# Two mixture layers: an order of single engines' parts, silu results kept in PSUM, the router margin folded into the weights

### Which function is being tuned?

```python
def _L0_ffn_ref(x, conv_w, Wq, Wk, Wv, Wg, router_w, Wout):
    x_prev = jnp.pad(x, ((0, 0), (1, 0), (0, 0)))[:, :l]
    x = jax.nn.silu(x_prev * conv_w[:, 0] + x * conv_w[:, 1])
    q = jax.nn.silu(x @ Wq)
    k = x @ Wk
    v = x @ Wv
    g = x @ Wg
    ...
    logits = jnp.einsum('bhld,hdr->bhlr', v, router_w)
    scores = jax.nn.softmax(logits, axis=-1)
    onehot = jax.nn.one_hot(jnp.argmax(scores, axis=-1), RATIO, dtype=scores.dtype)
    masked_scores = scores * onehot
    masked_ind = onehot
    sum_ind = jnp.cumsum(masked_ind, axis=2)
    norm = jnp.where(sum_ind > 0, 1.0 / jnp.maximum(sum_ind, 1.0), 0.0)[..., None]
    q_exp = q[:, :, :, None, :] * masked_scores[..., None] * norm
    k_exp = k[:, :, :, None, :] * masked_ind[..., None]
    ...
    qk = jnp.einsum('bhld,bhmd->bhlm', q_exp, k_exp) * HDK ** (-0.5)
    qk = qk * mask
    o = jnp.einsum('bhlm,bhmd->bhld', qk, v)
    mu = jnp.mean(o, axis=-1, keepdims=True)
    var = jnp.var(o, axis=-1, keepdims=True)
    o = (o - mu) / jnp.sqrt(var + EPS)
    out = jax.nn.silu(g) * o.reshape(b, l, d)
    out = out @ Wout
...
scores = jnp.einsum('bhnd,bhmd->bhnm', qf, kf) * scale    # attention B, scale = 1/sqrt(192)
```

### What does the change do?

- MIX_ORDER now lists the part of one engine at a time: each old step is broken into the shares of its engines (xn_act, xn_dve, norm, tap, conv, silu, low, gates, gate_silu, kv, v, qk, sign, count, prob, coef, weigh, first, total, square, gated, variance, root, invert, scale, turn, y_high, y_low, out, x), and the lists of both mixtures are new. The waits guarding shared buffers are stated where they were implied by the order.
- The silu of the convolution is written to the PSUM bank of the transposes; ScalarE copies its high part from there, and VectorE, not GpSimd, takes the low part m_C_lo. The bank stays held until then.
- The two logit columns of each head are replaced by their difference, made once from the router's product weights on VectorE (m_logit, before on ScalarE). The gates product is 400 columns wide where it was 416, and the copy of the logits 16 where it was 32. The subtraction, the negation and the maximum of each chunk go; tanh takes the signed margin, and its absolute value is taken afterwards.
- The scale of attention B leaves GpSimd's treatment of the weights and goes into the scale operand of the masked maximum on VectorE, which was -1.0.

```diff
@@ -32,7 +32,7 @@
 SCALE_B = float(NOPE + ROPE) ** -0.5
 
 MIX_LOGIT = MIX_DK + MIX_DV
-MIX_K = MIX_LOGIT + 2 * MIX_H
+MIX_K = MIX_LOGIT + MIX_H
...
@@ -47,32 +47,45 @@
 
 MIX_ORDER = {
     0: (
-        ("norm", 0), ("conv0", 0), ("conv1", 0), ("norm", 1), ("gates", 0), ("conv0", 1), ("kv0", 0),
-        ("qk0", 0), ("conv1", 1), ("between", 0), ("kv1", 0), ("qk1", 0), ("route", 0), ("kv2", 0), ("kv3", 0),
-        ("qk3", 0), ("qk2", 0), ("sums", 0), ("gates", 1), ("norm", 2), ("coef", 0), ("route", 1), ("kv0", 1),
-        ("products", 0), ("conv0", 2), ("conv1", 2), ("kv1", 1), ("qk0", 1), ("kv2", 1), ("qk1", 1), ("kv3", 1),
-        ("total", 0), ("norm", 3), ("qk2", 1), ("qk3", 1), ("variance", 0), ("sums", 1), ("gates", 2),
-        ("scale", 0), ("coef", 1), ("conv0", 3), ("kv0", 2), ("qk0", 2), ("products", 1), ("turn", 0),
-        ("kv1", 2), ("conv1", 3), ("kv2", 2), ("qk1", 2), ("total", 1), ("qk2", 2), ("kv3", 2), ("route", 2),
-        ("qk3", 2), ("sums", 2), ("between", 1), ("gates", 3), ("variance", 1), ("coef", 2), ("kv0", 3),
-        ("qk0", 3), ("scale", 1), ("products", 2), ("out", 0), ("kv1", 3), ("qk1", 3), ("turn", 1), ("kv2", 3),
-        ("kv3", 3), ("total", 2), ("qk3", 3), ("qk2", 3), ("route", 3), ("sums", 3), ("between", 2),
-        ("variance", 2), ("coef", 3), ("scale", 2), ("out", 1), ("products", 3), ("turn", 2), ("total", 3),
-        ("variance", 3), ("scale", 3), ("out", 2), ("between", 3), ("turn", 3), ("out", 3),
+        "xn_act 0", "xn_dve 0", "norm 0", "norm 1", "tap 0", "conv0 0", "xn_act 1", "silu1 0", "conv1 0",
+        "silu0 0", "tap 1", "xn_dve 1", "xn_act 2", "low0 0", "gates 0", "low1 0", "conv0 1", "silu0 1",
+        "gate_silu 0", "silu1 1", "xn_dve 2", "conv1 1", "sign 0", "kv0 0", "low0 1", "low1 1", "count 0",
+        "v0 0", "between 0", "v3 0", "qk3 0", "kv3 0", "qk0 0", "qk1 0", "qk2 0", "weigh 0", "gated 0", "v2 0",
+        "kv2 0", "kv1 0", "v1 0", "prob 0", "gate_silu 1", "gates 1", "sums 0", "norm 2", "coef 0", "kv0 1",
+        "conv0 2", "tap 2", "v0 1", "first 0", "prob 1", "conv1 2", "xn_dve 3", "kv2 1", "silu0 2", "v2 1",
+        "qk0 1", "silu1 2", "low0 2", "total 0", "v3 1", "qk2 1", "low1 2", "qk1 1", "variance 0", "kv3 1",
+        "sign 1", "xn_act 3", "kv1 1", "square 0", "qk3 1", "root 0", "v1 1", "scale 0", "count 1",
+        "gate_silu 2", "norm 3", "weigh 1", "tap 3", "gates 2", "kv0 2", "invert 0", "sums 1", "coef 1", "v0 2",
+        "silu0 3", "qk0 2", "gated 1", "conv0 3", "first 1", "v2 2", "turn 0", "conv1 3", "qk2 2", "prob 2",
+        "low0 3", "low1 3", "sign 2", "qk3 2", "kv2 2", "total 1", "silu1 3", "v3 2", "kv3 2", "kv1 2",
+        "y_low 0", "between 1", "gates 3", "kv1 3", "y_high 0", "qk1 2", "v1 2", "sums 2", "square 1",
+        "gate_silu 3", "count 2", "variance 1", "kv0 3", "coef 2", "out 0", "sign 3", "v0 3", "kv2 3",
+        "first 2", "root 1", "invert 1", "v1 3", "qk1 3", "scale 1", "x 0", "y_high 1", "y_low 1", "turn 1",
+        "v3 3", "qk0 3", "weigh 2", "total 2", "count 3", "gated 2", "variance 2", "kv3 3", "invert 2", "qk3 3",
+        "between 2", "square 2", "out 1", "qk2 3", "turn 2", "scale 2", "sums 3", "v2 3", "prob 3", "coef 3",
+        "out 2", "root 2", "y_high 2", "first 3", "square 3", "weigh 3", "root 3", "x 1", "total 3", "y_low 2",
+        "variance 3", "invert 3", "gated 3", "scale 3", "x 2", "between 3", "turn 3", "y_low 3", "out 3",
...
+        "silu0 0", "low0 0", "silu1 0", "tap 1", "low1 0", "conv0 1", "norm 1", "silu0 1", "conv1 1", "sign 0",
+        "silu1 1", "qk0 0", "gates 0", "kv0 0", "gate_silu 0", "v2 0", "kv2 0", "kv3 0", "v0 0", "kv1 0",
...
+        "prob 0", "count 0", "low1 1", "xn_act 2", "v3 0", "gated 0", "v1 0", "qk2 0", "low0 1", "xn_dve 2",
+        "gates 1", "gate_silu 1", "kv0 1", "tap 2", "qk1 0", "prob 1", "qk3 0", "sums 0", "coef 0", "silu0 2",
+        "norm 2", "qk0 1", "v0 1", "first 0", "conv0 2", "total 0", "v1 1", "square 0", "conv1 2", "silu1 2",
+        "kv1 1", "low0 2", "qk1 1", "xn_act 3", "variance 0", "kv2 1", "kv3 1", "sign 1", "scale 0", "root 0",
+        "turn 0", "low1 2", "xn_dve 3", "norm 3", "invert 0", "v3 1", "gates 2", "v2 1", "tap 3", "kv0 2",
+        "kv1 2", "qk2 1", "kv2 2", "qk3 1", "sums 1", "out 0", "count 1", "y_high 0", "gate_silu 2", "v0 2",
+        "coef 1", "square 1", "silu1 3", "weigh 1", "y_low 0", "v2 2", "first 1", "qk0 2", "total 1", "silu0 3",
+        "conv1 3", "v3 2", "conv0 3", "variance 1", "sign 2", "qk1 2", "low1 3", "count 2", "low0 3", "kv3 2",
+        "v1 2", "root 1", "x 0", "gates 3", "gated 1", "invert 1", "prob 2", "qk2 2", "scale 1", "qk3 2",
+        "gate_silu 3", "weigh 2", "turn 1", "sums 2", "y_high 1", "gated 2", "coef 2", "y_low 1", "first 2",
+        "kv0 3", "out 1", "qk0 3", "sign 3", "total 2", "square 2", "variance 2", "qk2 3", "prob 3", "kv2 3",
+        "v3 3", "qk3 3", "count 3", "invert 2", "qk1 3", "kv3 3", "v2 3", "sums 3", "scale 2", "x 1", "v0 3",
+        "root 2", "kv1 3", "turn 2", "weigh 3", "out 2", "coef 3", "y_low 2", "first 3", "x 2", "total 3",
+        "v1 3", "variance 3", "y_high 2", "square 3", "gated 3", "invert 3", "root 3", "turn 3", "out 3",
+        "y_low 3", "scale 3", "y_high 3", "x 3",
     ),
...
@@ -201,15 +222,9 @@
     do("a_end")
 
 
+    do("rstd", 0, NT)
     do("m_begin", 0)
-    do("rstd", 0, NT)
-    for name, c in MIX_ORDER[0]:
-        if name == "between":
-            do("b_weights", c)
-        elif name == "total":
-            do("m_total", 0, c)
-        else:
-            do("m_" + name, 0, c)
...
@@ -631,55 +656,69 @@
                     take(("m_v", *k, m_), ring("cols", (4, 5, 6, 7)), v_kept, *k, m_)
                     kv_made.expect("k", *k, m_)
                 kv_made.expect("v", *k, m_)
...
@@ -1183,12 +1225,6 @@
                     q.wait_ge(*valued.after(n))
                     e.activation(Z_hi[:, u % 2, hh, :], bank[kb][:, :], ACT.Identity,
                                  bias=bias[:, 2, h:h + 1]).then_inc(z_high.next(n), 1)
-                elif step == "m_logit":
-                    (w,) = k
-                    kb = bank_of[(step, w)][0]
-                    q.wait_ge(*logit_made.after(w))
-                    copy(mix_cols(raw, MIX_LOGIT, MIX_K),
-                         bank[kb][:, 0:KT * 32].rearrange("p (f n) -> p f n", f=KT)).then_inc(logit_kept.next(w), 1)
...
@@ -1216,34 +1252,39 @@
                         last = e.activation(xn[:, l, :], X[:, t, :], ACT.Identity, bias=M["shift"][:, t:t + 1],
                                             scale=rstd[:, t:t + 1])
                     last.then_inc(half_act.next(w, c), 1)
+                elif step == "m_tap":
+                    w, c = k
                     for f in range(KT):
-                        kb = bank_of[(step, w, c, f)][0]
+                        kb = bank_of[("m_norm", w, c, f)][0]
                         if c:
-                            q.wait_ge(*c_low.after(w, c - 1, f))
+                            q.wait_ge(*silued.after(w, c - 1, f))
                         q.wait_ge(*mix_turned.after(w, c, f))
                         e.activation(M["conv"][:, f, :], bank[kb][:, :], ACT.Copy,
                                      scale=conv_sb[:, f, 1:2]).then_inc(tapped.next(w, c, f), 1)
-                elif step in ("m_conv0", "m_conv1"):
-                    w, c = k
-                    f, conv = int(step[-1]), M["conv"]
+                elif step in ("m_silu0", "m_silu1"):
+                    w, c = k
+                    f = int(step[-1])
+                    kb = bank_of[("m_norm", w, c, f)][0]
+                    q.wait_ge(*convolved.after(w, c, f))
+                    e.activation(bank[kb][:, :], M["conv"][:, f, :], ACT.Silu).then_inc(silued.next(w, c, f), 1)
                     if c >= 3:
-                        q.wait_ge(*kv_made.after("v", w, c - 3, 3))
-                    q.wait_ge(*convolved.after(w, c, f))
-                    e.activation(conv[:, f, :], conv[:, f, :], ACT.Silu).then_inc(silued.next(w, c, f), 1)
+                        q.wait_ge(*gates_made.after(w, c - 3, 3))
+                        for m_ in range(BATCH):
+                            q.wait_ge(*kv_made.after("v", w, c - 3, m_))
                     q.wait_ge(*silued.after(w, c, f))
-                    copy(M["C_hi"][:, c % 3, f, :], conv[:, f, :]).then_inc(c_high.next(w, c, f), 1)
-                elif step == "m_gates":
+                    copy(M["C_hi"][:, c % 3, f, :], bank[kb][:, :]).then_inc(c_high.next(w, c, f), 1)
+                elif step == "m_gate_silu":
                     w, c = k
                     r = c % 2
                     for l in range(BATCH):
-                        kb = bank_of[(step, w, c, l)][0]
+                        kb = bank_of[("m_gates", w, c, l)][0]
                         if c >= 2:
                             q.wait_ge(*gate_done.after(w, c - 2))
                         q.wait_ge(*gates_made.after(w, c, l))
```

(158 more changed lines are left out.)

150 lines of the change are left out of this document (81 added, 69 removed), and 2 rows, old and new, of the table MIX_ORDER.

### Where does the old version spend its time?

How to read it: one execution, slowest core, us unless ns; L and a number is a source line. 1 busy time by engine, 2 the same in 40 slices (tenths; PEclk the granted TensorE clock), 3 DMA queues, 4 the chain that set the end, 5 groups by cost and what they waited for, 6 DMA issues and landing times.

```text
span 1397.6 us, 23500 instructions
## 1 busy us (share of the span) xinstructions
PE 1250.7 (89%) x8000; PEld 1082.2 (77%) x8000; DVE 1008.1 (72%) x2884; ACT 885.6 (63%) x2451; POOL 673.8 (48%) x704
## 2 busy tenths in 40 slices
PE   5899999999999999999966756999989989997785
PEld 4789999999999999999866754777777667775784
DVE  5766666666666666667738967788788868885696
ACT  3666666666666666666555415678678768775661
POOL 1734435253443534324437744466556546774453
PEclk8999999999999999999988979999999999999896
DMA  4000000000000000100021120000000000000001
GB/s 138 15 17 1 31 1 31 1 1 31 1 31 1 31 1 1 31 1 1 1 68 38 38 91 1 1 1 1 1 1 1 1 1 2 1 1 1 1 16 46
DMA packets 16631, 23.88 MB, mean 17 GB/s; under 512 B 5888, under 2 KB 13440, under 8 KB 15616
## 3 DMA queue, kind: packets, MB, share of 16 engines
q1 hardware_dynamic: 16512, 22.37, 5.1%
HBM read 20.27 MB, written 2.10 MB: 16 GB/s over the span
## 4 chain that ended last, share of the span: by engine, by line
PE 59%; DVE 22%; ACT 12%; POOL 3%; issue 3%; DMA 0%; POOLq 0%; DVEq 0%; ACTq 0%
PE bank L838 15%; PE bank L839 15%; PE bank L840 15%; PE bank L849 6%; PE bank L1083 4%; ACT b_probs L1158 4%; DVE bank L1437 3%; DVE m_oo L1600 2%; DVE b_qr L1692 2%; DVE stats L1359 2%; DVE b_Ul L1371 1%; DVE OP_lo L1371 1%; ACT b_Qh L1106 1%; PE bank L844 1%; ACT b_PT L1106 1%
## 5 line engine op out<-in xcount | busy, mean ns | idle before, releaser
L1766 POOL TENSOR_TENSOR a_probs<-a_probs,a_rinv 128x128 f32<-128x128 f32 (+3 forms) x256 | 184.7, 722 | 394.4 <-DVE a_rinv L1444 394.3
L1437 DVE CUSTOM_DVE_ANT_0 bank<-bank,mask 128x128 f32<-128x128 f32 (+3 forms) x512 | 249.6, 488 | 9.2 <-PE bank L840 7.2
L1158 ACT ACTIVATE a_probs<-bank,a_negmax 128x128 f32<-128x128 f32 (+3 forms) x256 | 135.4, 529 | 163.2 <-DVE a_negmax L1437 163.2
L1766 POOL TENSOR_TENSOR b_probs<-b_probs,b_rinv 128x256 f32<-128x256 f32 (+2 forms) x192 | 167.1, 877 | 132.3 <-DVE b_rinv L1444 125.8
L1158 ACT ACTIVATE b_probs<-bank,b_negmax 128x128 f32<-128x128 f32 (+3 forms) x256 | 134.9, 527 | 69.2 <-DVE b_negmax L1437 68.6
L849 PE MATMUL bank<-ident_f,b_probs 128*128 128x128 f32 x640 | 118.2, 283 | 20.0 <-ACT b_PT L1106 19.1
L1371 DVE TENSOR_TENSOR a_PTl<-bank,a_PTh 128x384 fp32r<-128x384 f32 (+2 forms) x256 | 115.9, 454 | 9.1 <-ACT a_PTh L1106 0.5
L1106 ACT ACTIVATE a_PTh<-bank 128x384 fp32r<-128x384 f32 (+2 forms) x256 | 105.3, 411 | 26.2 <-PE bank L849 25.7
L1106 ACT ACTIVATE b_PT<-bank 128x128 f32<-128x128 f32 (+3 forms) x256 | 110.9, 434 | 12.0 <-PE bank L849 11.9
L849 PE MATMUL bank<-ident_f,a_probs 128*128 128x128 f32 x640 | 111.7, 273 | 6.7 <-DVE a_PTl L1371 6.6
L1868 POOL TENSOR_TENSOR b_qr<-b_qr,b_qt 64x512 f32<-64x512 f32 x64 | 82.1, 1282 | 61.0 <-DVE b_qr L1692 59.8
(11 more groups left out here) (192 smaller groups left out, 4177.3 us busy)
## 6 DMA issues: line engine op xcount, KB each, us to landing
raw<-wa SPq DMA_DIRECT2D x7, 1024.0 KB, 4.8
X<-x SPq DMA_DIRECT2D x4, 512.0 KB, 7.0
b_wo<-wout_b SPq DMA_DIRECT2D x4, 512.0 KB, 4.5
out<-X SPq DMA_DIRECT2D x16, 128.0 KB, 1.8
raw<-wa SPq DMA_DIRECT2D x4, 256.0 KB, 5.5
b_qbt<-wqb_t SPq DMA_DIRECT2D x8, 128.0 KB, 2.6
b_wqraw<-wqb_pe SPq DMA_DIRECT2D x8, 128.0 KB, 4.7
raw<-wmix SPq DMA_DIRECT2D x2, 384.0 KB, 4.2
```

The source lines that it names most:

```text
L1158: e.activation(probs[:, n % 2, i, 0:cols], bank[kb][:, 0:cols], ACT.Exp, bias=negmax[:, n % 8, i:i + 1], scale=-1.0, accum_out=rowsum[:, n ...
L1437: e.tensor_tensor_reduce(s_ap, s_ap, mask[:, SEQ - cols:SEQ], (-SCALE_A, -1.0)[w], 3.0e38, ALU.add, ALU.min, (a_negmax, b_negmax)[w][:, n ...
L1766: e.tensor_tensor(pr, pr, (a_rinv, b_rinv)[w][:, n % 8, i:i + 1].to_broadcast([P, cols]), ALU.mult).then_inc(normed[w].next(n, i), 1)
```

### How fast was the old version?

| | before |
|---|---|
| time, median of 3 runs | 1398.6 us (1398.45 to 1399.16) |
| the profiled execution | 1399.35 us, span 1397.6 us |
| TensorE matmul | 1250.7 us (89%) |
| TensorE weight load | 1082.2 us (77%) |
| VectorE | 1008.1 us (72%) |
| ScalarE | 885.6 us (63%) |
| GpSimd | 673.8 us (48%) |

### What was expected?

The prediction took VectorE to set the pace in both mixtures. 5.1 us for the scalings, less 3.8 for the low parts, plus 8 for the order gave 9.3 us faster, 1389.3 us; range 1377 to 1400 us, 8 times in 10.

### Faster or slower?

About level: a run takes 0.45% less time than it did.

The changed kernel takes 1392.45 us (median of 5, 1391.37 to 1393.14) where the kernel before takes 1398.6 us (1398.15 to 1399.16). The ratio is 0.9955, with a 95% interval of 0.994 to 0.9969: faster by 6.15 us, or 0.45%. The profiled execution has a span of 1390.6 us, 7.0 us under the 1397.6 us of before.

What follows compares the result with a forecast made beforehand.

Steps and rivals of the forecast that it cites:

- VectorE sets the pace in both mixtures.: Both mixtures: VectorE taken as busiest engine, 104.16 of 148 us and 81.66 of 114 us, more than TensorE.
- The scalings give back 5.1 us.: First mixture, GpSimd's chain: removing two scalings of attention B's weights, 2.78 and 2.35 us, credited with 5.1 us.
- The low parts cost VectorE 1.9 us net in each mixture.: Each mixture: eight low parts add 5.5 us to VectorE, dropped subtractions save 3.6 us; 3.8 us cost in all.
- The order fills a tenth of the idle time, 8 us.: Both mixtures: parts of neighbouring chunks fill a tenth of VectorE's 76 idle us, 8 us back.
- The margin's move is too small to count.: Router margin, moved to VectorE: claimed too small to count, so given no size.
- The strongest way to the other side: Mixtures: sixteen low parts (11 us) exposed on VectorE, 5.1 us saved on GpSimd; 6 us slower, 1404.5 us; slower given 0.10.

### Why was the prediction right in direction and near in size, and wrong in its parts?

The forecast was 9.3 us faster, to 1389.3 us; measured were 6.15 us, to 1392.45 us, from 1398.6 us. That the sum came out near is luck: the first mixture gained more than forecast, for the most part in a way for which the forecast had no term, and that covers steps that failed.

The main cause of the measured gain is in the first mixture, which shrank from 121.0 to 107.3 us. Before, GpSimd's queue held a low part of chunk 1 ahead of the preparation of attention B's weights, and those weights ahead of the first weighing of values: the weights began 22.3 us after the stage's start and the weighing 41.2 us, although its coefficients were ready at 30.5 us. Taking only the scalings out of that queue gave 4.8 us (116.2 us). The other 8.8 us need two things at once, the low parts on VectorE and the new order, in which the weights run from 4.1 us on in idle time, the weighing begins at 29.6 us and the later chunks keep that lead. In the placements that were run neither does it alone. With the new order but the low parts on GpSimd the stage took 118.5 us: the weights began at 20.9 us, and the matrix products waited 11.4 us for low parts. With the low parts on VectorE but the old order it took 120.2 us, although its weights began at 3.9 us and its first weighing at 32.0 us: the last weighing began at 99.7 us there, at 84.8 us in the changed kernel and at 100.6 us before. Why the old order loses the lead is argued from VectorE's waits and not shown by a run of its own.

On the whole kernel little of those 8.8 us is left. With only the scalings moved the kernel took 1393.5 us against 1398.31 us before, with everything changed 1392.45 us against 1398.6 us. In the traces the two attentions, the second mixture and the stretch ahead of the first addition to X each took 1.5 to 2.6 us longer with everything changed than with the scalings moved alone.

Point by point:

- "VectorE sets the pace in both mixtures." Wrong. Its busy share was high, but with the low parts on GpSimd in the new order it was busy for 81.0 us in a stage of 118.5 us, and in the changed kernel for 82.1 us in one of 107.3 us. The share also took in more than the mixture: the first window ran 22 us into attention B. What these runs changed to make that difference is which instruction stands ahead of which in an engine's queue, and on which engine.
- "The scalings give back 5.1 us." Right for the old order: with only the scaling moved the kernel gained 4.8 us (1393.5 against 1398.31 us). In the changed kernel it isn't worth that: with the scaling put back the time rose by 2.6 us, of which the first mixture shows 1.8. The first weighing starts at 29.4 us even with the scalings back, so their saving overlaps with that of the freed queue, and the two could not be added at full size.
- "The low parts cost VectorE 1.9 us net in each mixture." The size of one was right (670 ns in the second mixture, forecast 686). That GpSimd's queue is rid of them was credited with nothing, and it is half of what the main gain needs. The balance was wrong in sign: from the first shift to the stage's end VectorE's busy time fell from 89.9 to 82.1 us and from 78.4 to 69.0 us. The forecast took busy time as work, but some of it was time in which VectorE was held up: in the second mixture the twelve additions that total the weighted values took 1082 ns on average before and 689 after, and the product of two tiles in SBUF, m_same and m_tri, 909 and 413, each on the same elements.
- "The order fills a tenth of the idle time, 8 us." A guess that no row sized, spread over both mixtures; it rested on 76 us of idle time of VectorE, of which the mixtures themselves had about 58 (31.1 and 27.4 us). In the first mixture the new order was worth 12.9 us with the low parts on VectorE, and it cost 2.4 us with them on GpSimd, so it has no size of its own. The second mixture, with all parts of the change, lost 0.3 us. There the new list has an addition to X, which waits for TensorE, ahead of the last totals on VectorE; with that one entry moved the second mixture took 102.3 us and the kernel 1388.1 us.
- "The margin's move is too small to count." This step failed outright: the two small instructions (0.19 us each) stand ahead of the centring and make VectorE wait for TensorE, 1.70 us in attention A and 2.48 us in B, and the attention behind them slips. In the traces A lost 2.1 and B 2.5 us. With the centring first the kernel took 1389.12 us, 3.3 us less; in its trace A gave back 1.9 us and B 0.5 us.
- The last 1.8 us of loss lie ahead of the first addition to X, where VectorE, ScalarE and GpSimd run the same instructions as before: the granted clock there was 0.74 between 50 and 60 us where it was 1.00 before. The traces of the other kernels reach this mark at 77.8 to 78.5 us, but for one at 79.7, which had 0.76 there. So this loss is put down to the execution and not to the change.

The strongest way to the other side, 1404.5 us, assumed that an order which fills nothing leaves all sixteen low parts, 11 us, exposed on VectorE. With the low parts on VectorE in the old order the kernel did take 1408.8 us, but not by that sum: in the trace its mixtures took 4.1 and 1.3 us more than with the scalings alone moved, 5.4 of the 11 us, and the attentions, which the rival left out, 4.1 and 2.8 us more.

The Trainium skill, page "SBUF — State Buffer", section "Who interferes with whom", states that a VectorE instruction with two SBUF inputs contends with a GpSimd instruction that reads SBUF, while one with at most one SBUF input, outside the 2-port modes, does not. The traces agree where GpSimd's own instruction had two inputs: the product of m_same and m_tri, two SBUF inputs, took 0.42 us before with GpSimd idle and 1.40 us beside a low part on GpSimd (1.52 us from 1310.28). They mostly don't where GpSimd's instruction read one tile. The first line here lies wholly inside a conversion of weights on GpSimd, one input, that ran for 2.78 us from 728.82:

```profile
730.90 0.42 DVE L1552 TENSOR_TENSOR m_same<-m_same,m_tri 128x256 f32<-128x256 f32 x1
...
1310.69 1.40 DVE L1552 TENSOR_TENSOR m_same<-m_same,m_tri 128x256 f32<-128x256 f32 x1
```

In the traces of this case seven such products ran for most of their length beside a one-input instruction of GpSimd: six took 0.41 to 0.43 us, one 0.88 us. The low parts with one input in PSUM took 627 to 692 ns all sixteen times, also while GpSimd was splitting weights (1.29 us for two at 719.35).

### What carries over to other kernels?

Read a queue, not a busy share: for each engine ask which instruction stands ahead of the one that others wait for, and whether it waits for a third engine. Moving work between engines and reordering the queues are one change: test them as a table of two by two, since here, in the first mixture, each alone lost (2.4 and 4.1 us) and both together won 8.8. Mark every stage, for a gain in one can be spent in the others: here the smallest edit, the scalings taken off GpSimd, gave 4.8 us by itself and the whole change 6.15. An instruction as short as 0.2 us that waits for another engine costs its wait to everything behind it; put independent work ahead of it.

### What was not expected of the hardware?

Busy time of VectorE is not all work where GpSimd runs beside it. A subtraction of 64 elements (L1541 before) took 0.22 us with GpSimd idle and 2.37 us beside a gating on GpSimd of 2.40 us, 910 ns on average in the second mixture, and the totals (L1600 before, L1675 after, the same twelve instructions) 1082 ns on average before and 689 after:

```profile
L1675 DVE TENSOR_TENSOR m_oo<-m_oo,m_ov 128x768 f32<-128x768 f32 (+2 forms) x12 | 8.3, 689 | 0.8
```

```profile
L1600 DVE TENSOR_TENSOR m_oo<-m_oo,m_ov 128x768 f32<-128x768 f32 (+2 forms) x12 | 13.0, 1082 | 2.3 <-POOL m_ov L1827 1.5
...
L1552 DVE TENSOR_TENSOR m_same<-m_same,m_tri 128x256 f32<-128x256 f32 x4 | 3.6, 909 | 0.1
```

In the second mixture after, none of the twelve totals runs beside an instruction of GpSimd; before, nine do, for 0.92 to 1.74 us, and the three that don't took 0.43 us each.

An engine so slowed shows no idle time, so the share of busy time overstates how near it is to its limit.
